# Routing table by eight-largest picks, residual rows through SyncE, and layer-norm rows kept in PSUM

## What was changed

The diff is long; its core is below. The names `first_rows`, `candidates` and `last_y` are new buffers; `r` and `centred` are gone.

1. **Routing.** The rows of the first 8 blocks come from one comparison (`candidates`) and one eight-largest instruction (`nc.vector.max`), 8 experts at a time, before the rest of the sort. `samples(t)` reads them from `first_rows` for t under 8. The table of later blocks (`later_table` on VectorE, `later_blocks` on TensorE, three small products) is finished after the first raw product has begun. There are 8 and then 7 warm-up matmuls.
2. **Queues.** The first `wi` goes from ScalarE's queue to SyncE's, ahead of all else there. Residual rows are four direct DMAs of 64 KB per block on SyncE, none indirect; `row_of`, its product and its two VectorE instructions are gone. At the start `wi` and `xT` of block 2 move ahead of `wo` of block 1, and `params` and residual rows behind it. In the loop `wi` and `xT` are issued three blocks ahead.
3. **Layer norm in PSUM.** The row sums are written back to their PSUM bank, the centred rows to the other half of the same bank. ScalarE's squares wait for the centring instead of the mean, and TensorE's next use of the bank (two blocks later) waits for the finished rows (`y_ready`).
4. **Order.** On VectorE `wo_low(t-1, 1)` and `h_low(t-1, 3)` go ahead of `centre(t-2, 1)`, `wo_low(t, 0)` and `h_low(t, 2)` ahead of `wi_low(t+1, 1)`; block 0's centring and finishing go later. On ScalarE `x_high(2)` goes ahead of `wo_high(1, 0)` and the squares go behind GELUs.
5. **End.** The last block's rows go to `last_y`, and their stores are issued behind the nest, with their addresses from the table by a register (`last_rows`).

```
+            nc.vector.scalar_tensor_tensor(candidates[:, 0:B], idx_i[0:E, 0:B], which_expert[:, 0:1], sample_row[:, :],
+                                           ALU.is_equal, ALU.mult).then_inc(picked, 1)
+            dve.wait_ge(picked, 1)
+            nc.vector.max(first_rows[:, :], candidates[:, :]).then_inc(samples_ready, 1)
...
         def _(sp):
-            sp.wait_ge(idx_loaded, 16)
+            load_first_wi(sp, 0)
...
             load_first_wi(sp, 1)
             load_xT(sp, 1)
+            load_wi(sp, 2, 2)
+            load_xT(sp, 2)
+            load_wo(sp, 1, 1)
             load_params(sp, 0, 0)
-            load_wi(sp, 2, 2)
-            load_wo(sp, 1, 1)
-            load_xT(sp, 2)
+            load_x(sp, 0)
             load_params(sp, 1, 1)
             load_wo(sp, 2, 2)
+            load_x(sp, 1)
+            load_wi(sp, 3, 3)
             load_params(sp, 2, 2)
+            load_xT(sp, 3)
+            load_x(sp, 2)
...
+            def iteration(t, blocks):
+                if t + 3 < blocks:
+                    load_wi(sp, t + 3, expert(sp, t + 3))
+                    load_xT(sp, t + 3)
+                if t + 2 < blocks:
+                    load_wo(sp, t + 2, expert(sp, t + 2))
                 if t >= 2:
                     store(sp, t - 2, (2, 3))
+                if t + 2 < blocks:
+                    load_params(sp, t + 2, expert(sp, t + 2))
+                    load_x(sp, t + 2)
+                store(sp, t - 1, (0, 1))
...
+            rows = last_rows(sp)
+            store_last(sp, rows, (0, 1, 2))
+            sp.wait_ge(last_stored, 6 * 16)
...
             def deviations(t, tile):
                 at = 2 * t + tile + 1
-                act.wait_ge(mean_done, at)
+                act.wait_ge(centred_done, at)
...
-                nc.vector.scalar_tensor_tensor(r[:, tile, :], sums_ps[:, t % 2, tile, 0:H], 1.0, xs[:, t % X_RING, tile, :],
+                nc.vector.scalar_tensor_tensor(rows_ps(t, tile), rows_ps(t, tile), 1.0, xs[:, t % X_RING, tile, :],
                                                ALU.mult, ALU.add, accum_out=total[:, tile:tile + 1]).then_inc(sums_taken, 1)
...
-                nc.vector.scalar_tensor_tensor(centred[:, tile, :], r[:, tile, :], less_mean[:, tile:tile + 1], row(1, t),
+                nc.vector.scalar_tensor_tensor(centred_ps(t, tile), rows_ps(t, tile), less_mean[:, tile:tile + 1], row(1, t),
                                                ALU.add, ALU.mult).then_inc(centred_done, 1)
...
                 if t >= 3:
+                    wo_low(t - 1, 1)
+                h_low(t - 1, 3)
+                if t == 2:
+                    finish(0, 0)
+                    finish(0, 1)
+                else:
                     centre(t - 2, 1)
...
                 elif half == 0 and t >= 2:
-                    pe.wait_ge(sums_taken, 2 * (t - 2) + tile + 1)
+                    pe.wait_ge(y_ready, 2 * (t - 2) + tile + 1)
```

More of the change, by code:

```diff
@@ L254, in load_xT, with load_x, store @@
                               xt[bass.ds(rows[j], 1), :, :].rearrange("o p f -> (o p) f")).then_inc(
[L255 to L261, removed]
+                                  first_x_loaded[j % 2] if t == 0 else xT_loaded[t % XT_RING], 16)
+        def load_x(eng, t):
             if t >= X_RING:
[L263 to L268, removed]
+                eng.wait_ge(stored[t % X_RING], 4 * loads_of(t - X_RING, X_RING))
+            rows = samples(eng, t)
+            for j in range(QUAD):
+                eng.dma_start(slot(t, j), xr[bass.ds(rows[j], 1), :, :].rearrange("o s h -> (o s) h")).then_inc(
+                    x_loaded[t % X_RING], 16)
+        def store(eng, t, slots, done=None):
             rows = samples(eng, t)
@@ L272, in store, with last_rows, store_last @@
                 eng.dma_start(out[bass.ds(rows[j], 1), :, :].rearrange("o s h -> (o s) h"), slot(t, j)).then_inc(
-                    stored[t % X_RING], 16)
+                    stored[t % X_RING] if done is None else done, 16)
+        def last_rows(eng):
+            end = eng.value_load(table[0:1, T_LAST:T_LAST + 1], min_val=QUAD, max_val=LATER)
+            return nc.values_load_multi_w_load_instructions(
+                table[0:1, bass.ds(end - QUAD, QUAD)], engines=[eng.engine], min_val=0, max_val=ROWS - 1,
+                skip_runtime_bounds_check_because="the sort places rows 0 to ROWS - 1")[1]
+        def store_last(eng, rows, slots):
+            for j in slots:
+                eng.wait_ge(last_y_ready, j // 2 + 1)
+                eng.dma_start(out[bass.ds(rows[j], 1), :, :].rearrange("o s h -> (o s) h"),
+                              last_y[(j % 2) * S:(j % 2 + 1) * S, j // 2, :]).then_inc(last_stored, 16)
         def from_block(eng, n, t, iteration, end):
@@ L388, in root, with iteration @@
                                         ALU.pow).then_inc(rstd_ready, 1)
-            def iteration(t, ahead, has=True):
+            def iteration(t, has=True):
                 if t >= 3:
@@ L711, in _ @@
             wi_low(0, 1)
+            later_table()
             h_low(0, 0)
@@ L719, in _ @@
             wi_low(1, 1)
+            dve.wait_ge(table_ready, 1)
+            n = entry(dve, T_BLOCKS, MAX_BLOCKS, E)
             wi_low(2, 0)
-            centre(0, 0)
             wi_low(2, 1)
-            h_low(1, 0)
             x_low(2)
             wo_low(1, 0)
-            centre(0, 1)
-            h_low(1, 1)
-            finish(0, 0)
-            wo_low(1, 1)
-            finish(0, 1)
-            h_low(1, 2)
+            h_low(1, 0)
+            h_low(1, 1)
+            centre(0, 0)
+            wo_low(1, 1)
+            h_low(1, 2)
+            centre(0, 1)
             for t in range(2, MIN_BLOCKS - 1):
@@ L771, in first_product @@
                 raw = t == 0 and q < RAW_FIRST
-                if raw and q == 0:
-                    pe.wait_ge(xT_loaded[0], 16 * QUAD)
-                    pe.wait_ge(first_wi_loaded[0][0], 16)
-                elif not raw:
+                if raw:
+                    pe.wait_ge(first_wi_loaded[0][q // (BANKS // 2)], 16)
+                    for pair in range(2):
+                        pe.wait_ge(first_x_loaded[pair], 32)
+                        for c in (2 * q, 2 * q + 1):
+                            columns = preact[:, q, (c % 2) * N:(c % 2 + 1) * N].rearrange("p (i j s) -> p j i s", j=2, s=S)
+                            for k in range(HC):
+                                last = nc.tensor.matmul(columns[:, pair, :, :], wi_in[:, 0, c, k, :], xT_in[:, 0, pair::2, k, :],
+                                                        start=(k == 0), stop=(k == HC - 1))
+                    last.then_inc(preact_ready, 1)
+                    return
+                else:
                     if q == (RAW_FIRST if t == 0 else 0):
@@ L783, in first_product @@
                     for k in range(HC):
-                        if raw:
-                            last = nc.tensor.matmul(columns.rearrange("p (j s) -> p j s", j=QUAD), wi_in[:, 0, c, k, :],
-                                                    xT_in[:, 0, :, k, :], start=(k == 0), stop=(k == HC - 1))
-                            continue
                         nc.tensor.matmul(columns, wi_lo[:, t % 2, c, k, :], xT_r[:, t % 2, k, 0, :], start=(k == 0),
@@ L828, in end @@
                     second_product(t - 1, part)
-            for q in range(BANKS):
+            first_product(0, 0)
+            later_blocks()
+            for q in range(1, BANKS):
                 first_product(0, q)
```

232 lines of the change are left out of this document (102 added, 130 removed).

## What the kernel has to compute

```
h = gelu(einsum('bsh,bhi->bsi', x, Wi[e]) + bi[e])      # 256 -> 1024, exact GELU
o = einsum('bsi,bih->bsh', h, Wo[e]) + bo[e]            # 1024 -> 256
r = o + x
mu = mean(r);  var = mean(square(r - mu))               # over the last axis
y = (r - mu) * rsqrt(var + 1e-12) * gamma[e] + beta[e]
```

## Where the time went without the edit

| | |
|---|---|
| median of three runs | 129.19 us (128.59 to 130.44) |
| profiled execution | 128.92 us, span 127.2 us |
| TensorE matmul busy | 112.7 us (89%), 888 instructions |
| VectorE busy | 100.5 us (79%), 191 |
| ScalarE busy | 95.6 us (75%), 186 |
| GpSimd busy | 62.4 us (49%), 84 |
| HBM read, written | 27.18 MB, 2.36 MB |

### One profiled run, no edit

How to read it: one execution, slowest core, us unless ns; L and a number is a source line. 1 busy time by engine, 2 the same in 40 slices (tenths; PEclk the granted TensorE clock), 3 DMA queues, 4 the chain that set the end, 5 groups by cost and what they waited for, 6 DMA issues and landing times.

```text
span 127.2 us, 2766 instructions
## 1 busy us (share of the span) xinstructions
PE 112.7 (89%) x888; PEld 110.1 (87%) x888; DVE 100.5 (79%) x191; ACT 95.6 (75%) x186; POOL 62.4 (49%) x84
## 2 busy tenths in 40 slices
PE   6999999958899957999999999999999999999200
PEld 6889989948899947999999999999999999999200
DVE  3462478869887679999999999999999899765610
ACT  3353993895999979799999999999999895553000
POOL 4037205072882889485664937656493057202300
PEclk9999999999999999999999999999999999999975
DMA  2799999999399829996996699699693010110220
GB/s 81 274 318 247 394 411 408 412 417 334 78 362 402 294 63 206 420 363 143 383 392 215 192 403 360 140 408 379 208 277 107 0 41 12 29 46 6 66 70 8
DMA packets 15510, 29.80 MB, mean 234 GB/s; under 512 B 2240, under 2 KB 9152, under 8 KB 15488
## 3 DMA queue, kind: packets, MB, share of 16 engines
q1 hardware_dynamic: 13920, 25.94, 58.2%
q0 software_dynamic: 864, 2.36, 5.9%
q10 hardware_dynamic: 704, 1.25, 2.9%
HBM read 27.18 MB, written 2.36 MB: 232 GB/s over the span
## 4 chain that ended last, share of the span: by engine, by line
PE 52%; DMA 15%; DVE 7%; POOL 6%; issue 6%; SPq 5%; ACT 4%; DVEq 0%; POOLq 0%; ACTq 0%
DMA wo_in<-w_out 9%; PE sums_ps L817 8%; PE preact L788 8%; PE preact L762 8%; PE sums_ps L762 8%; PE preact L761 8%; PE sums_ps L761 8%; DMA xs<-x_rows,row_of 6%; POOL rstd L387 2%; PE preact L741 2%; SPq L253 2%; POOL xs L377 2%; ACT squares L485 2%; DVE wo_r L621 2%; POOL xs L265 2%
## 5 line engine op out<-in xcount | busy, mean ns | idle before, releaser
L817 PE MATMUL sums_ps<-wo_r,h_lo 128*128 128x256 f32 x136 | 39.0, 287 | 3.2 <-DVE wo_r L621 2.3
L788 PE MATMUL preact<-xT_r,wi_lo 128*128 128x256 f32 x140 | 39.7, 284 | 1.4 <-issue 1.4
L761 PE MATMUL preact<-xT_r,wi_hi 128*128 128x256 f32 x140 | 39.4, 281 | 0.0
L762 PE MATMUL preact<-xT_r,wi_hi 128*128 128x256 f32 x140 | 39.3, 281 | 0.0
L761 PE MATMUL sums_ps<-wo_r,h_hi 128*128 128x256 f32 x136 | 38.3, 281 | 0.0
L762 PE MATMUL sums_ps<-wo_r,h_hi 128*128 128x256 f32 x136 | 38.2, 281 | 0.0
L817 PEld LDWEIGHTS sums_ps<-wo_r,h_lo 128*128 128x128 f32 x136 | 25.6, 188 | 4.0 <-issue 2.5
L788 PEld LDWEIGHTS preact<-xT_r,wi_lo 128*128 128x128 f32 x140 | 26.4, 188 | 1.7 <-issue 1.6
L265 POOL DMA_INDIRECT xs<-x_rows,row_of x18 | 22.2, 1233 | 10.1 <-DVE row_of L608 5.7
L633 DVE TENSOR_TENSOR h_lo<-preact,h_hi 128x512 fp32r<-128x512 f32 x34 | 23.3, 684 | 4.7 <-ACT h_hi L477 4.4
L761 PEld LDWEIGHTS preact<-xT_r,wi_hi 128*128 128x128 f32 x140 | 26.4, 189 | 0.0
(11 more groups left out here) (70 smaller groups left out, 112.3 us busy)
## 6 DMA issues: line engine op xcount, KB each, us to landing
wo_in<-w_out SPq DMA_DIRECT2D x8, 1024.0 KB, 5.7
wi_in<-w_in SPq DMA_DIRECT2D x7, 1024.0 KB, 9.4
params<-vectors SPq DMA_DIRECT2D x9, 388.0 KB, 8.6
y_rows<-xs SPq DMA_DIRECT2D x35, 64.0 KB, 2.4
xT_in<-x_columns SPq DMA_DIRECT2D x34, 64.0 KB
wi_in<-w_in ACTq DMA_DIRECT2D x2, 512.0 KB, 3.7
wo_in<-w_out SPq DMA_DIRECT2D x2, 512.0 KB, 4.4
wi_in<-w_in SPq DMA_DIRECT2D x2, 512.0 KB, 8.3
```

Source lines behind the costliest of these rows:

```text
L761: nc.tensor.matmul(columns, weight, parts[:, 0, :], start=False, stop=False)
L762: return nc.tensor.matmul(columns, weight, parts[:, 1, :], start=False, stop=stop)
L788: nc.tensor.matmul(columns, wi_lo[:, t % 2, c, k, :], xT_r[:, t % 2, k, 0, :], start=(k == 0), stop=False)
L817: nc.tensor.matmul(columns, h_lo[:, t % 2, c, tokens], wo_r[:, t % 2, c, 0, :], start=(c == 0), stop=False)
```

## Measured

New time over old: 0.969, so faster.

The changed kernel takes 125.09 us (median of four; 124.46 to 126.80) against 129.81 for the kernel before, taken beside it: a ratio of 0.969, with a 95% interval of 0.963 to 0.974. A second comparison, `after_again`, gave 124.7 us and 0.965 (0.956 to 0.973). All ratios here leave out executions in a slower state of the chip, so they are not quite those of the medians. The prediction was 122.3, with a range of 119.9 to 126.3 that holds the time. The profiled execution took 124.69 us with a span of 122.8, so the span is 4.4 us shorter than before; the working of the prediction had 6.9.

What follows compares the result with a forecast made beforehand. TensorE was taken as the bound from 48.55 us on, VectorE nearly a second. 128.92 - 1.0 (start) - 4.1 (waits) - 1.8 (end) gave 122.0 on the profiled execution, 122.3 on the median; range 119.9 to 126.3.

Steps and rivals of the forecast that it cites:

- Start: Kernel's start: picks ready sooner and TensorE's pace rising 2 us sooner start the stream at 9.6, -1.0 us.
- The index's delay: At the start, the index load beside wi traffic was to land 0.3 us later, between 0 and 2.0.
- the third rival: At the start, a late index or warm-ups holding TensorE make the gain 0: 123.3 us; chance 0.12.
- Waits of TensorE: Between start and second_product(2, 1): most of 4.6 us of waits go, 0.5 left, restart at 43.4; -4.1 us.
- The named waits: Ahead of wo_low(2, 1): wo of block 1 1.6 us sooner, waits for mean (1.55) and root (1.60) gone.
- two limits: At second_product(2, 1): other engines' chain allows 42.2, TensorE's own pace 42.95; the later was taken to hold.
- Steady: Steady stretch: TensorE bounds it, so 0; VectorE's block goes from 10.99 to 10.7 us.
- The second rival: VectorE becomes the bound by writing PSUM, at 1.0 us a write: 132.3 us; chance 0.06.
- End: After the last matmul: leaving the nest before the last stores outweighs later squares; -1.8 us, bounds -2.9 and -1.0.
- The wait of the squares: In the last tiles, squares wait for the centring, 0.48 twice in series: last finish 0.95 us later.
- The exit: At the end, SyncE's 2.9 us of leaving the nest moves ahead of the last stores: -2.9.
- The first rival: Residual rows come late by SyncE's queue; a 3 us slip delays the restart as much: 125.3 us; chance 0.18.

Runs made afterwards that it cites:

- wi_on_act: Changed kernel with the first wi issued by ScalarE's queue again, behind the index load; 124.23 us, ratio 0.954 to the kernel before.
- wi_act_short: Changed kernel with the first wi back on ScalarE's queue and four warm-ups in place of seven in the second group; 124.2 us, ratio 0.958.
- ln_sbuf_late: Changed kernel with all rows and centred rows back in SBUF, squares still behind the centring; 126.02 us, ratio 0.976.
- ln_sbuf_early: Changed kernel with layer norm in PSUM undone: rows and centred rows in SBUF, squares free at the mean; 124.65 us, ratio 0.965.
- early_end: Changed kernel with only the last three tiles ahead of the very last in SBUF, their squares free at the mean; 124.17 us, ratio 0.964.

## Review

### Why the prediction came out as it did

**Start, -1.0 predicted, -0.68 measured.** The pace rose ahead of the raw product, as the step had it: its weight loads take 192 ns throughout, where they went from 333 down to 190. The raw product begins at 7.82 instead of 8.26, takes 1.88 us to the next work instead of 2.34 (in 16 matmuls of 128 columns, where there were 8 of 256), and the three table products add 0.22. In the eleven profiles with this start the stream began at 9.10 to 9.92, so 0.68 is the least of 0.68 to 1.5. The picks, 0.24 and 0.19 us, were priced right (0.25 each). The index's delay was 0.93 us, not 0.3; *wi_on_act* shows that the `wi` beside it is the cause (8 KB of bias moved with it). By the Trainium skill, "DMA: Bandwidth & Descriptors", section "Queues, rings and completion order", a DMA engine empties a whole packet of one queue before it turns to the next, an estimated 1.3 us here; the 0.93 is nearer to that. It cost nothing all the same: in the changed kernel's profile the warm-ups, to 7.8, end later than `xT` is there, at 7.31. Both conditions of the third rival were there, a late index and warm-ups that hold TensorE, and still the start came forward. The part of the step that fell is that the start adds to the time: *wi_act_short* has another -1.2 and keeps none of it.

**Waits of TensorE, -4.1 predicted, -4.03 measured**, and the agreement is luck in part. The prediction priced the stops at their idle time, 4.6 us. Ahead of the last of them the starts read

```profile
45.96 0.28 PE L762 MATMUL preact<-xT_r,wi_hi 128*128 128x256 f32 x1
48.55 0.36 PE L817 MATMUL sums_ps<-wo_r,h_lo 128*128 128x256 f32 x1 [2.31 <-DVE wo_r L621]
```

which is 2.59 from start to start, 2.47 over a matmul's step of 0.12, where the idle time is 2.31. Counted so, the stops cost 5.8 us before; 1.84 of that is left, where the step left 0.5. One error made up for the other.

The named waits did shrink: block 1's `wo` is at ScalarE by 22.16 (1.8 us sooner), and VectorE waits for no root there. But which of the two limits holds was wrong. The prediction let TensorE's own pace decide (42.95) over the chain of the other engines (42.2). TensorE would have been there at 42.5, and the chain held it to 43.84, 1.64 later than its sum. ScalarE shows where:

```profile
30.59 0.47 ACT L506 ACTIVATE squares<-sums_ps,less_mean 128x256 f32<-128x256 f32 x1 [0.65 <-DVE sums_ps L662]
...
31.67 1.06 ACT L455 ACTIVATE wi_hi<-wi_in 128x1024 fp32r<-128x1024 f32 x1 [0.51 <-DMA wi_in<-w_in]
33.34 0.81 ACT L489 ACTIVATE preact<-preact,params 128x256 f32<-128x256 f32 x2 [0.61 <-DMA params<-vectors]
```

The wait for a mean, 1.55 before, was to go and is 0.65 for a centring; 0.51 for `wi` and 0.61 for `params` are new. The three are 1.77 us, about what the chain is late, though no run takes out just these. Behind them VectorE waits 1.9 us for ScalarE's `h_hi` between 34 and 41.

The two new waits are for loads. The working gave the chain the whole landing rate of the earlier trace rows; the same stretch now reads

```profile
18.00:25.00 7.00, 7.00 (x62) 7.00 (x61) 6.55 (x8) 5.72 (x10) 0.72 (x1) 1.00 1.04 370
```

370 GB/s in place of 409 at a DMA share of 1.04 in both; from 21 to 36 us, in stretches of 3 us, it reads 316 to 351. The residual rows of the first blocks, in pieces of 1 KB, are now among the weights there, but they are not all of it: from 33 to 36 us 22 KB of rows are moved in 1.03 MB, and the rate is 342. Why it fell stays open. So the restart came 0.44 later than the step said, though TensorE itself was 0.5 earlier.

**Steady, 0 predicted, 0 measured**: TensorE is the bound there, as the step said. What the step said of VectorE did not come. Finishing costs 477 ns and not 413, centring 493 and not 485: the -0.07 for one operand less in SBUF is not there. Against the medians before (485 and 475) the rows differ by +8 and +2 ns. The Trainium skill, "VectorE: DVE Perf Modes", section on the TRN2 errata, has a dearer PSUM source, an estimated 65 ns for each; these rows don't show it. The second rival's price of 1.0 us for a write to PSUM is refuted by 0.49. VectorE is busy 9.25 of 10 us from 50 on, 9.86 before, mostly since `x_low` takes

```profile
L641 DVE TENSOR_TENSOR xT_r<-xT_in,xT_r x9: 679/682/881, 8.0 to 92.0; 128x512 fp32r<-128x512 f32 x9
```

(ns min, median, max) where its median was 1228. It begins inside GpSimd's residual once, where it did so seven times; that is the new order, as *ln_sbuf_late* has it too.

Yet a period of VectorE is not shorter but longer: 11.23 us; it was 10.98 before (50.90 to 61.88), and the prediction had 10.7. The changed kernel and *ln_sbuf_early*:

```profile
47.05 0.68 DVE L641 TENSOR_TENSOR xT_r<-xT_in,xT_r 128x512 fp32r<-128x512 f32 x1
58.28 0.68 DVE L641 TENSOR_TENSOR xT_r<-xT_in,xT_r 128x512 fp32r<-128x512 f32 x1
...
48.86 0.68 DVE L643 TENSOR_TENSOR xT_r<-xT_in,xT_r 128x512 fp32r<-128x512 f32 x1
59.82 0.68 DVE L643 TENSOR_TENSOR xT_r<-xT_in,xT_r 128x512 fp32r<-128x512 f32 x1
```

With the squares free at the mean it is 10.96 us; in *ln_sbuf_late*, with the rows in SBUF and the squares behind the centring, 11.23 again. So the squares' wait costs the other engines 0.27 us in each block, and TensorE's 11.4 hides it with 0.17 to spare.

**End, -1.8 predicted, +0.35 measured: the step that failed.** Over the seven profiles with this end it is -0.24 to +0.53. Two of its terms were mis-sized. The wait of the squares was 0.95 and measured 1.4 to 1.9, since it stands three times in series, not two, and holds up the finishing of block 7, behind which SyncE issues its last store of the nest. The exit was -2.9 + 0.15 and gave 1.1 to 1.5. The stores of the two queues, SyncE's and ScalarE's:

```profile
112.90 1.13 SPq L279 DMA_DIRECT2D y_rows<-xs  x2
118.31 1.84 SPq L293 DMA_DIRECT2D y_rows<-last_y  x3
...
120.32 0.58 ACTq L293 DMA_DIRECT2D y_rows<-last_y  x1
```

SyncE leaves the nest at 114, 0.5 us after the last matmul's start, where the prediction had it gone 0.3 before it. The length of the exit was right (SyncE's addresses are read at 117.1, 3.1 us after), but the stores are then issued one behind the other from 118.31 to 120.2, though the tile of the first two is finished at 115.94 and the last one at 118.37. ScalarE, which is out at 117.1 as well, issues its own only at 120.32. Why ScalarE stands some 2.1 us there with no wait in the trace was not tested; in *wi_on_act* its store goes at 118.55, and the span is no shorter. In *early_end*, with the squares of the last tiles free, both of SyncE's lines come about 1 us earlier:

```profile
111.96 1.13 SPq L281 DMA_DIRECT2D y_rows<-xs  x2
117.14 1.85 SPq L295 DMA_DIRECT2D y_rows<-last_y  x3
```

**The first rival** (rows late by the new queue) did not happen: GpSimd waits 2.95 us for block 2's rows at 35.02, against what was predicted, but the root behind it is there before VectorE wants it, at 42.

**The signs.** Of those that were to show the prediction right, TensorE's waits (one of 1.18 us), GpSimd's rows, VectorE's period and the 7.1 us of the end did not come; the restart, at 43.84, is near. Of those that were to show it wrong, the wait of TensorE for `wo_r` in block 2 came, and the cast after 3.5 (3.72, now behind the comparison and the pick). No centring is over 0.55 us.

### What to carry to other kernels

A wait that another engine hides in the steady stretch was paid in full at the end, where nothing hides it: count it there once for each tile that is left, along every engine's order, and let the last tiles go another way. Where several engines are behind together, an earlier start of one or an exchange of two instructions moved the wait and not the end. Price a stop from start to start, not by the idle time alone. An operand put into PSUM kept its instruction from colliding with GpSimd (0.49 us against 1.00), which counts for the time only where that engine is the bound.

### What the runs showed beyond that

The pace of TensorE in the warm-up differs from one execution to the next, at a granted clock of 1.00: the same 14 matmuls took 1.83 to 2.86 us, and the fp32r stream began anywhere from 9.10 to 9.92 us, in eleven executions with the same start. Leaving the nest took 3.1 us on SyncE and 3.2 on ScalarE in the changed kernel, 2.8 and 2.7 in *early_end*. The root on GpSimd, 0.55 us alone, took up to 1.56 before, when it started beside VectorE's 1.22 us low parts of weights; in the changed order it never takes over 0.553.
